# Expert threshold search with 16 candidates per expert on partitions, a compact tie step, 8 KB weight rows, and the first weight remainders on DVE

## The chip, the core and the metric

The kernel runs on one core of one Trainium2 chip. The metric is the device time of one execution, in microseconds (us); lower is better. TensorE (PE) multiplies matrices into PSUM, VectorE (DVE), ScalarE (ACT) and GpSimd (POOL) work elementwise, SyncE (SP) issues most of the transfers. POOL issues the table gathers.

## The reference, cut to what matters

The input is 8 sequences of 256 byte tokens. The model is one layer in three parts:

```
h = encode(byte embedding, gated mean of six hashed n-gram embeddings)        # 96 gathers of 128 rows
h = h + attention(layernorm(h))                                               # Taylor feature map, causal, 8 heads
x = layernorm(h).reshape(2048, 128)
probs = softmax(x @ Wr, axis=0)                   # over the 2048 tokens, for each of 8 experts
vals, idx = top_k(probs.T, 1024)                  # each expert takes its 1024 best tokens
out_e = gelu(selected @ W1 + b1) @ W2 + b2        # 128 -> 512 -> 128, per expert
h = h + scatter_add(vals * out_e)
```

The kernel does not gather tokens for an expert. It runs every expert over all 2048 tokens and multiplies the output by a weight per token, which is the probability where the token is among the expert's 1024, and 0 elsewhere. For this it needs each expert's 1024th largest probability exactly, and the rule for ties (the earlier token wins). It finds that threshold by a search over the bits of the float: 30 bits, from the top down, a digit at a time.

## The kernel before, in words

**Front.** Sequences are pipelined, n = 0 to 7. POOL issues twelve gathers a sequence (L443, L433); PE adds them up (`sum_rows`, L1076), encodes (`encode`, L1087 and L1088), and runs attention (`spread`, `scores`, `attend`, L1122 to L1154); DVE normalises (`moments` with `vareps` L753, `normalise`), weighs scores (L792), and in `tail_norm` normalises again for the router and the experts. `transpose_x2` (L1184) and `router` (L1193) end a sequence: eight logits for each token, on 8 partitions. After its last gather POOL forms the remainders of the weights of experts 0 and 1 (`low_weights`: w minus its rounded part, L457 and L459, all operands in SBUF) and clears the accumulator `acc` (L477, L478).

**Softmax.** When the logits of all sequences are there, DVE takes the maximum, ACT the exponential over 8 x 2048 with a running sum (L645), DVE divides (L896).

**Experts.** A step k = 4e + c is expert e on chunk c of 512 tokens; there are 32. In each step PE does `hidden` for the four quarters f of the hidden layer (three products each: high and low parts) and `output` of step k-1 (twelve products); ACT takes GELU twice per quarter (L618 rounded, L621 full); DVE forms the low part of each quarter (`low_hidden`, L866). PE's `hidden(k, f)` waits for `low_hidden(k-1, f)`, which frees its PSUM bank; `output(k-1)` waits for the four low parts of k-1.

**Held experts.** The outputs of experts 0 to 3 (steps 0 to 15) can't be weighed yet, since the search is going on beside them. ACT keeps them in SBUF (L661). From step 16 on, DVE in every step multiplies a held chunk by its weights (L1010, `held_part`), adds it (L1017), and weighs and adds the fresh output (L972, L981).

**Search.** At step 1 PE transposes the probabilities to 128 tokens x 8 experts per tile (`key`). Steps 2 to 11 each find one digit of 3 bits, for all experts at once: DVE compares each key with 7 candidates (L904, 128 x 896), counts over the 16 tiles (L911), PE adds up over the partitions (L1298), and DVE turns the counts into the next candidates (L916 to L928). This stands in DVE's queue around `low_hidden(k, 0)` and `(k, 1)`. Step 12 settles ties with a running sum over tiles, and the weights come out transposed at step 13 (`w_tr`). SP stores them in DRAM (64 KB) and loads each expert's 2048 weights back to all 128 partitions (`load_token_weights`, L355, 1 MB each, in runs of 512 bytes): five loads, of which the second (expert 0) is what step 16's L1010 waits for. Then come the weights W1 and W2 of experts 6, 7 and (unused) 0, each behind a wait for POOL's split of an earlier expert, and behind them the loads of experts 2, 6, 3 and 7; that of expert 2 is needed at step 24. All of these stand in SP's one queue in this order. POOL splits expert e+1 (L468 to L459) once `output` of expert e-1 is through.

## Time and profile before

| | us |
|---|---|
| median of 3 runs (395.59 to 398.09) | 397.34 |
| the profiled execution | 396.68 |
| its span | 394.9 |
| PE busy | 322.4 |
| DVE busy | 273.9 |
| ACT busy | 248.1 |
| POOL busy | 134.1 |

The span is the time from the first to the last instruction in the trace; the execution's own time is 1.78 us longer. Busy times are of the whole span, in which four stages follow each other: gathers and attention (0 to about 133), the rest of attention without gathers (to about 183), the search beside experts 0 to 3 (to about 262), and the remaining experts. A share of busy time says nothing about which engine bounds a stage; for that one reads what waits for what in that stage.

### The profile page before, as it was taken

The page shows a single profiled execution, that of the slowest core. Times are in us where ns is not written, and L with a number is a line of the kernel's source. Part 1 is how long each engine was busy: PE and PEld are TensorE (multiplying, and loading weights), DVE is VectorE, ACT ScalarE, POOL GpSimd, SP SyncE. Part 2 cuts the span into 40 slices and gives each one's busy share as a digit, 9 for nine tenths or more (in the row PEclk, how much of TensorE's full clock was granted, in tenths as well). Part 3 has the DMA queues.
Part 4 walks back from the last instruction along what each step waited for, and adds up shares of the span by engine and source line. Part 5 has one row for each costly group of instructions (what it writes and reads, how often), then busy time and mean ns, then how long its engine had stood idle before and what let it go on. Part 6 is the DMA issues. An engine that isn't in the chain of part 4 may idle for free.

```text
span 394.9 us, 5767 instructions
## 1 busy us (share of the span) xinstructions
PE 322.4 (82%) x1790; PEld 249.0 (63%) x1790; DVE 273.9 (69%) x645; ACT 248.1 (63%) x477; POOL 134.1 (34%) x166
## 2 busy tenths in 40 slices
PE   1166889879789768856898998999819999699996
PEld 0155667667567646534576776778617888478885
DVE  6803427576583958655799999984238899589995
ACT  1211455557454445777988888899906888648890
POOL 6777777777777910000004003030210040300400
PEclk9999899999998969996999999999968999979999
DMA  5411212112121220000000101005855744456103
GB/s 136 143 47 47 55 47 56 48 47 53 47 53 48 62 78 2 2 0 0 0 2 11 44 2 53 0 6 63 109 138 101 140 92 107 116 122 107 28 0 106
DMA packets 31783, 22.88 MB, mean 58 GB/s; under 512 B 2897, under 2 KB 29010, under 8 KB 31698
## 3 DMA queue, kind: packets, MB, share of 16 engines
q1 hardware_dynamic: 28690, 16.32, 19.6%
q0 software_dynamic: 3072, 6.30, 6.2%
q8 instruction: 11, 0.18, 0.2%
q14 instruction: 10, 0.08, 0.1%
HBM read 21.49 MB, written 1.11 MB: 57 GB/s over the span
## 4 chain that ended last, share of the span: by engine, by line
DVE 24%; POOL 20%; PE 19%; DMA 14%; issue 11%; ACT 5%; SPq 4%; POOLq 0%; DVEq 0%; ACTq 0%
POOL arena L433 16%; DMA w_bc<-weights_scratch 10%; DVE hid_lo L866 7%; DVE cnt L911 4%; PE psum L1197 4%; PE psum L1198 4%; PE psum L1199 4%; POOL arena L443 3%; DVE ge L904 3%; SPq L349 3%; DMA w_in<-in_w 3%; DVE vareps L753 2%; SPq L355 1%; ACT hid_hi L618 1%; ACT psum L621 1%
## 5 line engine op out<-in xcount | busy, mean ns | idle before, releaser
L618 ACT ACTIVATE hid_hi<-psum,b_e 128x512 fp32r<-128x512 f32 x128 | 90.3, 706 | 30.6 <-PE psum L1199 30.1
L866 DVE TENSOR_TENSOR hid_lo<-psum,hid_hi 128x512 fp32r<-128x512 f32 x128 | 85.3, 685 | 18.2 <-ACT psum L621 17.9
L433 POOL DMA_INDIRECT arena<-in_table,index_b x84 | 81.5, 971 | 29.1 <-issue 23.5
L621 ACT ACTIVATE psum<-psum,b_e 128x512 f32<-128x512 f32 x128 | 87.1, 680 | 0.0
L1197 PE MATMUL psum<-x_hi,w_hi 128*128 128x512 f32 x128 | 53.3, 416 | 15.3 <-DVE hid_lo L866 15.2
L468 POOL CAST w_hi<-w_in 128x512 fp32r<-128x512 f32 x7 | 4.3, 613 | 173.3 <-issue 81.8
L1197 PE MATMUL psum<-hid_hi,w_hi 128*128 128x512 f32 x128 | 52.9, 413 | 0.0
L1199 PE MATMUL psum<-x_lo,w_hi 128*128 128x512 f32 x128 | 51.9, 405 | 0.0
L1198 PE MATMUL psum<-x_hi,w_lo 128*128 128x512 f32 x128 | 51.8, 405 | 0.0
L1198 PE MATMUL psum<-hid_hi,w_lo 128*128 128x512 f32 x128 | 51.5, 402 | 0.0
L1199 PE MATMUL psum<-hid_lo,w_hi 128*128 128x512 f32 x128 | 51.2, 400 | 0.0
L1076 PE MATMUL psum<-arena 128*128 128x128 f32 x192 | 30.6, 320 | 23.0 <-DMA arena<-in_table,index_b 12.5
L1076 PEld LDWEIGHTS psum<-arena 128*128 128x128 f32 x192 | 27.9, 228 | 25.8 <-issue 20.3
L1197 PEld LDWEIGHTS psum<-x_hi,w_hi 128*128 128x128 f32 x128 | 24.6, 192 | 24.4 <-DVE hid_lo L866 17.8
L510 ACT ACTIVATE arena<-psum 128x384 f32<-128x384 f32 x64 | 27.7, 487 | 2.8 <-PE psum L1137 1.9
L1197 PEld LDWEIGHTS psum<-hid_hi,w_hi 128*128 128x128 f32 x128 | 25.3, 198 | 5.5
L1199 PEld LDWEIGHTS psum<-x_lo,w_hi 128*128 128x128 f32 x128 | 24.8, 194 | 6.1
L502 ACT ACTIVATE mean_t<-psum 128x128 f32<-128x128 f32 x16 | 4.4, 277 | 38.4 <-PE psum L1076 38.4
L1198 PEld LDWEIGHTS psum<-hid_hi,w_lo 128*128 128x128 f32 x128 | 25.2, 197 | 5.3
L1199 PEld LDWEIGHTS psum<-hid_lo,w_hi 128*128 128x128 f32 x128 | 24.9, 195 | 5.6
L1198 PEld LDWEIGHTS psum<-x_hi,w_lo 128*128 128x128 f32 x128 | 24.9, 194 | 5.1
L533 ACT ACTIVATE hid_hi<-psum 128x512 fp32r<-128x512 f32 x32 | 18.6, 597 | 14.1 <-PE psum L1123 13.7
(174 smaller groups left out, 541.2 us busy)
## 6 DMA issues: line engine op xcount, KB each, us to landing
w_bc<-weights_scratch SPq DMA_DIRECT2D x9, 1024.0 KB, 24.1
w_in<-in_w SPq DMA_DIRECT2D x18, 256.0 KB, 3.2
arena<-in_table,index_b POOLq DMA_INDIRECT x84, 2.5
out<-w_bc SPq DMA_DIRECT2D x4, 256.0 KB, 2.3
w_bc<-in_x_flat SPq DMA_DIRECT2D x1, 512.0 KB, 5.7
arena<-in_table,index POOLq DMA_INDIRECT x12
win_i<-in_windows SPq DMA_DIRECT2D x1, 64.0 KB, 1.8
encb<-in_enc_byte_t SPq DMA_DIRECT2D x1, 64.0 KB
```

The costliest lines, as they stand in the source:

```text
L349: sp.dma_start(w1_in[:, par, :], w1[bass.ds(e, 1), :, :].rearrange("a p f -> p (a f)"))\
L433: nc.gpsimd.indirect_dma_start(rows[:, par, c, :], None, table, bass.IndirectOffsetOnAxis(ap=index_b[:, par, c:c + 1], axis=0))\
L510: nc.scalar.activation(probs[:, g, j, :], ps_score(2 * g + j)[:, 0:3 * P], ACT.Square, bias=1.0, scale=0.25).then_inc(s["sq_ready"], 1)
L533: nc.scalar.activation(qk4[:, g, :, :], halves(psum[:, spread_bank(n, g), :]), ACT.Copy)\
L618: nc.scalar.activation(hid_hi[:, c % 2, f, :], ps_hid[f], ACT.Gelu, bias=b1_e[:, par, f:f + 1]).then_inc(s["hi_ready"], 1)
L621: nc.scalar.activation(ps_hid[f], ps_hid[f], ACT.Gelu, bias=b1_e[:, par, f:f + 1]).then_inc(s["hid_ready"], 1)
L866: V.tensor_tensor(hid_lo[:, c % 2, f, :], ps_hid[f], hid_hi[:, c % 2, f, :].bitcast(F32), ALU.subtract)\
L911: V.tensor_reduce(cnt[:], ge[:].rearrange("p j t e -> p j e t"), AX.X, ALU.add)\
L1076: ins = mm(ps_sums[a], rows[:, par, a * NG + k, :], gate_diag[:, a, k, :], start=k == 0, stop=k == NG - 1)
L1197: mm(o, wh, xh, start=first, stop=False)
L1198: mm(o, wl, xh, start=False, stop=False)
L1199: return mm(o, wh, xl, start=False, stop=last)
```

## The change

1. The router's weights are repeated 16 times (`wr_rep`), so the logits and probabilities stand on 128 partitions: 16 equal rows an expert.
2. A digit has 4 bits. Partition 16e + j tests candidate j of expert e: one operation compares the 2048 probabilities with the partition's candidate and counts (`count_reached`). PE adds the hits of an expert's partitions with a 0/1 matrix (`same`), and gets the digit. Eight digits, at steps 1 to 8, ties at step 9. The matmul of the counts stands behind three quarters of `output` and no longer behind one.
3. The tie step works on a 128 x 128 copy (`key_c`), which SP stores and loads through DRAM once the probabilities are there. There is no transposition before or after.
4. The weights lie in DRAM as 8 rows of 8 KB, and are loaded to the partitions as such.
5. The remainders of experts 0 and 1 are formed by DVE in `front_only`, behind `values(0)`. POOL builds `same` and `earlier` after the gathers, when seven sequences' logits are copied, and clears `acc` when all are.

```diff
-DIGIT = 3
-CANDS = (1 << DIGIT) - 1
+DIGIT = 4
+CANDS = 1 << DIGIT
+PLACES = tuple(max(KEY_BITS - DIGIT * (n + 1), 0) for n in range(-(-KEY_BITS // DIGIT)))
...
-        scratch = nc.dram_tensor("weights_scratch", (TILES, EXPERTS, P), F32, kind="Internal").ap()
+        scratch = nc.dram_tensor("weights_scratch", (EXPERTS, TILES * P), F32, kind="Internal").ap()
+        key_scratch = nc.dram_tensor("key_scratch", (EXPERTS, TILES * P), F32, kind="Internal").ap()
...
-        logits_t = w_bc[0:EXPERTS, 1, 0, :]
-        probs_t = w_bc[0:EXPERTS, 1, 1, :]
+        logits_t = w_bc[:, 1, 0, :]
+        probs_t = w_bc[:, 1, 1, :]
+        reached = w_bc[:, 0, 1, :]
...
+        ps_digit = psum[:, 4, 0:1]
+        ps_before = psum[:, 3, 0:1]
...
+        SEARCH_STEPS = {1 + n: n for n in range(len(PLACES))}
+        TIES_STEP = 1 + len(PLACES)
...
             def load_token_weights(kind, e, par):
-                sp.dma_start(w_bc[:, kind, par, :].rearrange("p (t q) -> p t q", q=P),
-                             scratch[:, bass.ds(e, 1), :].rearrange("t a q -> t (a q)")
-                             .partition_broadcast(P)).then_inc(wbc_landed[kind][par], 16)
+                sp.dma_start(w_bc[:, kind, par, :], scratch[e, :].partition_broadcast(P))\
+                    .then_inc(wbc_landed[kind][par], 16)
...
+
+            sp.wait_ge(s["pt_ready"], 1)
+            sp.dma_start(key_scratch, probs_t[0:P:CANDS, :]).then_inc(s["key_stored"], 16)
+            sp.wait_ge(s["key_stored"], 16)
+            sp.dma_start(key_c[:], key_scratch.rearrange("e (t q) -> (e t) q", q=P))\
+                .then_inc(s["key_landed"], 16)
...
-            sp.wait_ge(s["wt_ready"], 1)
-            sp.dma_start(scratch.rearrange("t e q -> (t e) q"), w_tr[:]).then_inc(s["w_stored"], 16)
+            sp.wait_ge(s["w_ready"], 1)
+            sp.dma_start(scratch.rearrange("e (t q) -> (e t) q", q=P), w_c[:]).then_inc(s["w_stored"], 16)
             sp.wait_ge(s["w_stored"], 16)
...
+            pool.wait_ge(s["log_ready"], BATCH)
+            sel_link = Chain("sel_chain")
+            nc.gpsimd.memset(same[:], 1.0)
+            nc.gpsimd.memset(earlier[:], 1.0).then_inc(sel_link.sem, 1)
+            for m in (same, earlier):
+                view = m[:].rearrange("p (e j) -> p e j", j=CANDS)
+                pool.wait_ge(sel_link.sem, sel_link.next())
+                nc.gpsimd.affine_select(out=view, in_=view, compare_op=ALU.is_ge, fill=0.0, base=0,
+                                        pattern=[[-CANDS, EXPERTS], [0, CANDS]], channel_multiplier=1)\
+                    .then_inc(sel_link.sem, 1)
+                pool.wait_ge(sel_link.sem, sel_link.next())
+                nc.gpsimd.affine_select(out=view, in_=view, compare_op=ALU.is_ge, fill=0.0, base=CANDS - 1,
+                                        pattern=[[CANDS, EXPERTS], [0, CANDS]], channel_multiplier=-1)\
+                    .then_inc(sel_link.sem, 1)
+            pool.wait_ge(sel_link.sem, sel_link.next())
+            nc.gpsimd.affine_select(out=earlier[:], in_=earlier[:], compare_op=ALU.is_ge, fill=0.0,
+                                    base=-1, pattern=[[1, P]], channel_multiplier=-1)\
+                .then_inc(s["sel_ready"], 1)
+
...
-            for par in range(2):
-                low_weights(par, par)
 
             middle = TILES * P // 2
+            pool.wait_ge(s["log_ready"], BATCH + 1)
             nc.gpsimd.memset(acc[:, 0:middle], 0.0).then_inc(s["acc_ready"], 2)
             nc.gpsimd.memset(acc[:, middle:], 0.0).then_inc(s["held_added"], 2)
-            pool.wait_ge(s["o_mm"], 2 * BATCH)
             nc.gpsimd.memset(held_at(HELD_STEPS - 1), 0.0).then_inc(s["held_zero"], 1)
...
+            act.wait_ge(s["in_ffn"], 48)
+            nc.scalar.activation(wr_rep[:], wr[:].unsqueeze(2).to_broadcast([P, EXPERTS, CANDS]), ACT.Copy)\
+                .then_inc(s["wr_ready"], 1)
...
+            def low_weights(par):
+                dve.wait_ge(s["whi_ready"], 2 * (par + 1))
+                V.tensor_tensor(w1_lo[:, par, :], w1_in[:, par, :], w1_hi[:, par, :].bitcast(F32),
+                                ALU.subtract)
+                V.tensor_tensor(w2_lo[:, par, :, :], w2_in[:, par, :, :],
+                                w2_hi[:, par, :, :].bitcast(F32), ALU.subtract).then_inc(s["w_split"], 1)
...
                 values(0)
+                for par in range(2):
+                    low_weights(par)
...
-            for j in range(CANDS):
-                V.memset(digits[:, j:j + 1], (j + 1) << (KEY_BITS - DIGIT))
-                V.memset(cand[:, j, :], (j + 1) << (KEY_BITS - DIGIT))
+            V.tensor_copy(cand_id[:], row_id[:]).then_inc(link.sem, 1)
+            dve.wait_ge(link.sem, link.next())
+            V.tensor_scalar(cand_id[:], cand_id[:], CANDS - 1, None, ALU.bitwise_and).then_inc(link.sem, 1)
+            dve.wait_ge(link.sem, link.next())
+            V.tensor_copy(cand_f[:], cand_id[:]).then_inc(link.sem, 1)
+            for n, place in enumerate(PLACES):
+                V.tensor_scalar(steps_at[:, n:n + 1], cand_id[:], place, None, ALU.logical_shift_left)
+            V.tensor_scalar(cand[:], cand_id[:], PLACES[0], None, ALU.logical_shift_left)
+            V.tensor_scalar(thr_next[:], cand_id[:], PLACES[1], None, ALU.logical_shift_left)
+            dve.wait_ge(link.sem, link.next())
+            V.tensor_scalar(counted[:, 0:1], cand_f[:], 1.0, None, ALU.is_ge).then_inc(link.sem, 1)
+            dve.wait_ge(link.sem, link.next())
+            V.tensor_scalar(counted[:, 1:2], cand_f[:], float(1 << (PLACES[-2] - PLACES[-1])),
+                            counted[:, 0:1], ALU.is_lt, ALU.mult).then_inc(link.sem, 1)
+            dve.wait_ge(link.sem, link.next())
             dve.wait_ge(s["exp_ready"], 1)
...
+            def count_reached(n):
+
+                if n == 0:
+                    dve.wait_ge(s["pt_ready"], 1)
+                V.tensor_scalar(reached, probs_t, cand[:].bitcast(F32), None, ALU.is_ge, ALU.add,
+                                accum_out=cnt[:]).then_inc(link.sem, 1)
                 dve.wait_ge(link.sem, link.next())
...
+                last = n == len(PLACES) - 1
+                V.tensor_scalar(hit[:], cnt[:], float(CAP), counted[:, last:last + 1], ALU.is_ge, ALU.mult)\
+                    .then_inc(s["hit_ready"], 1)
+
+            def take_digit(n):
+
+                dve.wait_ge(s["digit_mm"], n + 1)
+                V.tensor_scalar(digit[:], ps_digit, float(1 << PLACES[n]), None, ALU.mult)\
                     .then_inc(link.sem, 1)
                 dve.wait_ge(link.sem, link.next())
-                V.tensor_tensor(cand[:], digits[:].unsqueeze(2).to_broadcast([P, CANDS, EXPERTS]),
-                                thr[:].unsqueeze(1).to_broadcast([P, CANDS, EXPERTS]), ALU.bitwise_or)\
+                V.tensor_tensor(cand[:], digit[:], thr_next[:], ALU.bitwise_or)
+                V.tensor_tensor(thr[:], digit[:], thr[:], ALU.bitwise_or).then_inc(link.sem, 1)
+                dve.wait_ge(link.sem, link.next())
+                if n + 2 < len(PLACES):
+                    V.tensor_tensor(thr_next[:], thr[:], steps_at[:, n + 2:n + 3], ALU.bitwise_or)\
+                        .then_inc(link.sem, 1)
+                    dve.wait_ge(link.sem, link.next())
+
...
+            def count_ties():
+                thr_f = thr[:].bitcast(F32)
+                dve.wait_ge(s["key_landed"], 16)
+                V.tensor_scalar(gt[:], key_c[:], thr_f, None, ALU.is_gt, ALU.add, accum_out=n_row[:, 0:1])\
+                    .then_inc(link.sem, 1)
+                V.tensor_scalar(eq[:], key_c[:], thr_f, None, ALU.is_equal, ALU.add,
+                                accum_out=n_row[:, 1:2]).then_inc(link.sem, 1)
+                dve.wait_ge(link.sem, link.next() + 1)
+                link.next()
+                V.tensor_copy(n_row_bf[:], n_row[:]).then_inc(s["ties"], 1)
+                V.tensor_tensor_scan(eq_cum[:], ones[:], eq[:], 0.0, ALU.mult, ALU.add)
+                V.tensor_tensor(gt[:], gt[:], key_c[:], ALU.mult).then_inc(link.sem, 1)
+                dve.wait_ge(link.sem, link.next())
+                V.tensor_tensor(eq[:], eq[:], key_c[:], ALU.mult).then_inc(link.sem, 1)
+                dve.wait_ge(link.sem, link.next())
+
+            def token_weights():
+                dve.wait_ge(s["ties_mm"], 1)
+                V.tensor_scalar(need_eq[:], ps_before, -1.0, float(CAP), ALU.mult, ALU.add)\
                     .then_inc(link.sem, 1)
                 dve.wait_ge(link.sem, link.next())
...
+                V.scalar_tensor_tensor(out=w_c[:], in0=eq_cum[:], scalar=need_eq[:], in1=eq[:],
+                                       op0=ALU.is_le, op1=ALU.mult).then_inc(link.sem, 1)
                 dve.wait_ge(link.sem, link.next())
...
+                V.tensor_tensor(w_c[:], w_c[:], gt[:], ALU.add).then_inc(s["w_ready"], 1)
...
                 if k in SEARCH_STEPS:
-                    pe.wait_ge(s["cnt_ready"], k - KEY_STEP)
-                    mm(ps_cnt, ones_bf[:], cnt[:], start=True, stop=True).then_inc(s["cnt_mm"], 1)
+                    if k == 1:
+                        pe.wait_ge(s["sel_ready"], 1)
+                    pe.wait_ge(s["hit_ready"], k)
+                    mm(ps_digit, same[:], hit[:], start=True, stop=True).then_inc(s["digit_mm"], 1)
                 if k == TIES_STEP:
-                    pe.wait_ge(s["cnt_ready"], k - KEY_STEP)
                     pe.wait_ge(s["ties"], 1)
-                    mm(ps_cnt[:, 0, :], ones_bf[:], cnt[:, 0, :], start=True, stop=True)
-                    mm(ps_rank, before[:], eq_bf[:], start=True, stop=False)
-                    mm(ps_rank, ones_bf[:], eq_cum_bf[:], start=False, stop=True)\
+                    mm(ps_before, same[:], n_row_bf[:, 0:1], start=True, stop=False)
+                    mm(ps_before, earlier[:], n_row_bf[:, 1:2], start=False, stop=True)\
                         .then_inc(s["ties_mm"], 1)
...
+                    if f == 2 and searching is not None:
...
-                        searching = k if straight and k > KEY_STEP else None
+                        searching = k if straight else None
+                        if straight and k == 2:
+                            pe.wait_ge(s["log_ready"], BATCH + 1)
```

Three places in the queues, as they are before and after the change.

DVE, a search step before (L904 to L928 count and form the digit, L866 is `low_hidden`):

```order
L904 TENSOR_TENSOR ge<-key,cand 128x896
L911 TENSOR_REDUCE cnt<-ge 128x56
L866 TENSOR_TENSOR hid_lo<-psum,hid_hi 128x512 x2
L916 TENSOR_SCALAR digits<-digits 128x7
L918 TENSOR_SCALAR hit<-psum 128x56
L921 TENSOR_REDUCE digit<-hit 128x8
L924 SCALAR_TENSOR_TENSOR thr<-digit,thr 128x8
L928 TENSOR_TENSOR cand<-digits,thr 128x56
L866 TENSOR_TENSOR hid_lo<-psum,hid_hi 128x512 x2
```

and with the change (L897 is now `low_hidden`):

```order
L945 TENSOR_SCALAR w_bc,cnt<-w_bc,cand 128x2048
L949 TENSOR_SCALAR hit<-cnt,counted 128x1
L897 TENSOR_TENSOR hid_lo<-psum,hid_hi 128x512 x2
L955 TENSOR_SCALAR digit<-psum 128x1
L958 TENSOR_TENSOR cand<-digit,thr_next 128x1
L959 TENSOR_TENSOR thr<-digit,thr 128x1
L962 TENSOR_TENSOR thr_next<-thr,steps_at 128x1
L897 TENSOR_TENSOR hid_lo<-psum,hid_hi 128x512 x2
```

Two passes over 896 columns and five small ones have become one over 2048 and five over one column.

POOL, from the last gathers on, before:

```order
L433 DMA arena<-in_table,index_b 128x128 x12
L448 REGISTER_ALU
L448 COMPARE_AND_BRANCH
L457 TENSOR_TENSOR w_lo<-w_in,w_hi 128x512
L459 TENSOR_TENSOR w_lo<-w_in,w_hi 128x512
L457 TENSOR_TENSOR w_lo<-w_in,w_hi 128x512
L459 TENSOR_TENSOR w_lo<-w_in,w_hi 128x512
L477 MEMSET acc 128x1024
L478 MEMSET acc 128x1024
L480 MEMSET arena 128x512
```

and with the change:

```order
L436 DMA arena<-in_table,index_b 128x128 x12
L451 REGISTER_ALU
L451 COMPARE_AND_BRANCH
L459 MEMSET same 128x128
L460 MEMSET earlier 128x128
L464 AFFINE_SELECT same<-same 128x128
L468 AFFINE_SELECT same<-same 128x128
L464 AFFINE_SELECT earlier<-earlier 128x128
L468 AFFINE_SELECT earlier<-earlier 128x128
L472 AFFINE_SELECT earlier<-earlier 128x128
L498 MEMSET acc 128x1024
L499 MEMSET acc 128x1024
```

The four remainders are gone from here; seven small passes stand in their place, behind a wait for the logits.

DVE, the end of `front_only` and the start of sequence 1, with the change:

```order
L800 TENSOR_TENSOR qk_lo<-psum,qk_hi 128x512
L807 COPY v_a<-psum 128x16x16
L858 TENSOR_TENSOR w_lo<-w_in,w_hi 128x512
L860 TENSOR_TENSOR w_lo<-w_in,w_hi 128x512
L858 TENSOR_TENSOR w_lo<-w_in,w_hi 128x512
L860 TENSOR_TENSOR w_lo<-w_in,w_hi 128x512
L767 BN_STATS stats<-psum 128x6 x2
```

Before, the statistics of sequence 1 (L745, now L767) came right behind the copy of the values (L785, now L807).

## Rows read from the trace of the kernel before

**Rows 1.** The page, its chain that ended last, by engine.

```profile
DVE 24%; POOL 20%; PE 19%; DMA 14%; issue 11%; ACT 5%; SPq 4%; POOLq 0%; DVEq 0%; ACTq 0%
```

**Rows 2.** Waits: who waited for whom, total us, times, longest us.

```profile
DVE held_part L1010 <- DMA w_bc<-weights_scratch: 15.1, 2, 10.7
```

**Rows 3.** DVE in order of time, end of the gathers: start us, duration us.

```profile
134.23 5.98 DVE L753 TENSOR_SCALAR vareps<-mv 128x2 f32<-128x2 f32 x1
```

**Rows 4.** POOL in order of time, behind its last gather.

```profile
133.47 1.28 POOL L457 TENSOR_TENSOR w_lo<-w_in,w_hi 128x512 fp32r<-128x512 f32 x1
...
139.24 0.94 POOL L478 MEMSET acc<- 128x1024 f32 x1
```

**Rows 5.** PE in order of time, sequences 4 and 5 at the same places.

```profile
122.33 0.86 PE L1154 MATMUL psum<-arena,v_a 128*32 128x256 f32 x16
...
125.66 0.39 PE L1087 MATMUL psum<-encn,mean_t 128*128 128x128 f32 x2
...
135.18 1.57 PE L1076 MATMUL psum<-arena 128*128 128x128 f32 x12 [0.58 <-DMA arena<-in_table,index_b]
...
142.14 1.51 PE L1154 MATMUL psum<-arena,v_a 128*32 128x256 f32 x16
...
147.32 0.39 PE L1087 MATMUL psum<-encn,mean_t 128*128 128x128 f32 x2
```

**Rows 6.** DVE in order of time, softmax, search and step 16.

```profile
186.49 1.27 DVE L896 TENSOR_SCALAR w_bc<-w_bc,rsum 8x2048 f32<-8x2048 f32 x1
...
193.25 1.09 DVE L904 TENSOR_TENSOR ge<-key,cand 128x896 bf16<-128x896 f32 x1
...
200.60 1.74 DVE L911 TENSOR_REDUCE cnt<-ge 128x56 bf16<-128x896 bf16 x1
...
204.06 0.17 DVE L924 SCALAR_TENSOR_TENSOR thr<-digit,thr 128x8 int32<-128x8 int32 x1
204.26 0.22 DVE L928 TENSOR_TENSOR cand<-digits,thr 128x56 int32<-128x56 int32 x1
...
204.52 1.29 DVE L866 TENSOR_TENSOR hid_lo<-psum,hid_hi 128x512 fp32r<-128x512 f32 x2
...
205.72 1.08 DVE L904 TENSOR_TENSOR ge<-key,cand 128x896 bf16<-128x896 f32 x1
...
256.06 0.28 DVE L936 TENSOR_TENSOR eq_bf<-key,thr 128x128 bf16<-128x128 f32 x1
...
281.66 0.69 DVE L866 TENSOR_TENSOR hid_lo<-psum,hid_hi 128x512 fp32r<-128x512 f32 x1 [0.47 <-ACT psum L621]
```

**Rows 7.** Groups by form: count, busy us, mean ns of one, idle before.

```profile
L792 DVE SCALAR_TENSOR_TENSOR arena<-arena,tri 128x512 f32<-128x512 f32 x32 | 21.9, 686 | 5.9 <-ACT arena L510 5.6
...
L831 DVE TENSOR_REDUCE mx_seq<-w_bc 8x1 f32<-8x256 f32 x4 | 1.6, 404 | 4.8 <-ACT w_bc L544 4.8
```

**Rows 8.** DVE in order of time, the held products (first one of a step).

```profile
305.12 0.68 DVE L1010 TENSOR_TENSOR held_part<-arena,w_bc 128x512 f32<-128x512 f32 x1
...
310.66 0.68 DVE L1010 TENSOR_TENSOR held_part<-arena,w_bc 128x512 f32<-128x512 f32 x1
...
342.88 1.70 DVE L1010 TENSOR_TENSOR held_part<-arena,w_bc 128x512 f32<-128x512 f32 x1 [4.36 <-DMA w_bc<-weights_scratch]
...
383.81 0.68 DVE L1010 TENSOR_TENSOR held_part<-arena,w_bc 128x512 f32<-128x512 f32 x1
```

**Rows 9.** Windows: length, busy of PE, PEld, DVE, ACT, POOL, granted PE clock, DMA share, GB/s.

```profile
290.00:292.00 2.00, 0.00 (x0) 0.00 (x0) 0.00 (x0) 0.00 (x0) 0.00 (x0) 0.50 0.55 148
```

**Rows 10.** SP's queue in order of time: issue start us, us.

```profile
265.56 0.33 SPq L370 DMA_DIRECT2D weights_scratch<-w_tr  x1
267.10 34.50 SPq L355 DMA_DIRECT2D w_bc<-weights_scratch  x5
...
327.34 27.09 SPq L355 DMA_DIRECT2D w_bc<-weights_scratch  x4
```

**Rows 11.** The page, DMA issues: KB each, us to landing.

```profile
w_bc<-in_x_flat SPq DMA_DIRECT2D x1, 512.0 KB, 5.7
```

154 lines of the change are left out of this document (36 added, 118 removed).

## The prediction

> **What bounds the kernel now.** I read the chain that ended last first. It is shared by DVE (24%), POOL (20%), PE (19%) and transfers (14%) [rows 1]: four stages, each with its own limit. Up to about 133 us POOL's gathers set the pace, and the change leaves them alone. Then I read the waits. The one that no stage can excuse is DVE's on the broadcast weights: L1010 waited 15.1 us in two places [rows 2], 4.36 of them at step 24 [rows 8], so 10.7 at step 16. Last I read three stretches in order of time.
>
> Behind the gathers, one small DVE operation takes 5.98 us for 256 values, from 134.23 to 140.21 [rows 3]. Over the same time POOL runs its four remainders and two clearings, back to back, from 133.47 to 140.18 [rows 4]. DVE ends when POOL ends. PE had its sums done at 135.18 + 1.57 = 136.75 and started attention's second half at 142.14 [rows 5], and then ran slowly: the same sixteen products took 0.86 us a sequence earlier, now 1.51 [rows 5]. From there to the next encode it took 147.32 - 142.14 = 5.18 us, a sequence earlier 125.66 - 122.33 = 3.33 [rows 5].
>
> In the search, DVE is the limit: from 193.25 to 256.06 ten digits, 6.28 us each [rows 6]. A step that DVE does not hold up takes 5.54 us (310.66 - 305.12) [rows 8], which is PE's 24 products.
>
> At step 16, DVE had its two quarters done at 281.66 + 0.69 = 282.35 [rows 6] and waited for the weights; at step 24 again. PE stopped, and its clock fell to 0.50 (1.2 GHz) [rows 9]. What both stalls cost, clock included: L1010 of step 31 starts at 383.81 [rows 8]; fifteen steps at 5.54 to 5.6 behind 282.35 would put it at 365.5 to 366.4. Middle: **17.9 us**.
>
> **The change, part by part.** All sums are against the profiled execution: span 394.9, its own time 396.68, 0.66 below the median of 397.34.
>
> *First remainders to DVE.* They go behind `values(0)`, where DVE waits for the second sequence's rows, which POOL is still gathering; four operations of the kind L866 (0.6 to 0.69 each [rows 6]) are 2.6 us there. That work has cover as long as DVE's idle time there is longer than 2.6 us; if it were not, PE's next encode would wait for `moments` by the difference, and the gathers, a sequence ahead, would still not. I cost it at 0. At 134 us POOL is now idle, so the small operation should take its usual time, under 0.3 us. PE then can go on at 136.75, plus about 0.4 for the transposes of x: 137.2 in place of 142.14, and to the next encode 3.33 in place of 5.18, since PE has not stood still and keeps its clock. Gain 4.9 + 1.9 = **6.8 us**. The chain behind it (divisions, normalisation, last scores) is as before.
>
> *Small parts of the front.* The router's matmul gives 128 rows in place of 8 with the same 256 columns: 0. The logits' copy, the exponential and L896 keep their columns per partition: 0. Repeating Wr is one ACT operation while ACT waits for weights: 0. DVE's set-up of candidates (sixteen operations of one column, at most 0.2 each where one waits for the other [rows 6], else less, about 2 us) lies beside ACT's exponential of 2048 columns, which it can just fill: 0 to 0.5. `key_c` goes out and back while the search runs, and is needed 45 us later: 0. On SP it stands before the weights of experts 4 and 5, which wait for POOL much longer: 0. `same` is built in seven passes; even at the 1.28 us of a pass four times as wide [rows 4] they are 9 us, behind a wait that opens well before the maximum: 0.
>
> *The search.* One step of DVE: count, hit, two low parts, digit, candidate, threshold, next threshold, two low parts. The trace has no counting pass of 2048 columns. Lower bound: L896, the same kind of operation on as many columns without a sum, 1.27 us [rows 6]. Upper: the rate of L911, 1.74 us for 896 strided columns [rows 6], which gives 4.0. Between them the reduction L831 (256 columns, 0.404) and L792 (512 columns, 0.686) [rows 7], both one column after the other: 1.10 ns a column more, so 0.686 + 1536 x 1.10 = 2.4 us. I take 2.4, since a running sum is a reduction over contiguous columns, as L831 is. A dependent small operation is 0.20 from start to start (204.06 to 204.26), two low parts 1.20 (204.52 to 205.72) [rows 6]. Sum: 2.4 + 0.2 + 1.2 + 0.2 + 0.1 + 0.2 + 0.2 + 1.2 = 5.7 us, without the next threshold 5.5. PE wants 5.54, so DVE still leads, barely. PE's matmul of the hits comes 21 of 24 products into its step, 0.2 us behind DVE's hit, and DVE reaches the digit a low part later: no wait is added.
>
> The Trainium skill ("SBUF — State Buffer", section "Who interferes with whom") says that `tensor_scalar` enters a two-port mode, but not in the form that also writes its accumulator. By that rule L896 is no guide to the count, and the one-column-a-cycle price stands; by L896's 1.27 the steps would be PE's 5.54 and the sum 1 us lower. No row shows the accumulating form on DVE.
>
> Before: first count at 193.25, ties at 256.06. Now: probabilities at 186.49 + 1.27 = 187.8 [rows 6]; step 1 counts until 190.2, its hit 190.4, four low parts and the digit until 193.5. So step 2 starts at 193.5, as late as before, but with one digit found (the key step is gone). Seven more digits, five at 5.7 and two at 5.5: 39.5, ties at 233.0, step 9. The tie step has two passes with sums, a scan, two products and three short ones over 128 columns, about 2.9 us, with four low parts 5.3, under PE's 5.54. From step 9 on PE leads: step 16 is seven steps of 5.57 later, 272.0, and its L1010 another 3.1 behind (two quarters through PE, ACT and DVE): 275.1 against 282.35. Gain **7.2 us**.
>
> *The broadcasts.* The weights are ready near 237; store until 239 (before: 265.56 to 267.10 [rows 10]). L1010 needs the second load at 275, 36 us later. Before, five loads held SP for 34.5 us [rows 10], and the second landed with 293.05 - 267.10 = 26 at most (282.35 + 10.7). Even so slow it now lands at 265. The 8 KB rows have one like them: x for the one-hots, 512 KB in 5.7 us [rows 11], so 11.4 per MB at worst. The first stall goes. The second load group was late because SP's queue was: it was issued at 327.34 and its first piece came with 342.88, 15.5 us [rows 8, 10]. Now SP is free, and the group waits for POOL's split of expert 6: output of step 19 is through about 2 us behind step 20's L1010 (275.1 + 22.3 = 297.4), and the split is four passes of at most 1.28 [rows 4], so issue at 304.5, needed at step 24's L1010, 319.7: 15.2 us. At the old pace that just misses by 0.3, at x's pace it lands 4 us early. I take no stall. Gain **17.9 us**.
>
> **Sum**: 6.8 + 7.2 + 17.9 = 31.9. Span 363.0, own time 364.8; set against the median, 365.4. Forecast **365 us**.
>
> **Rivals.**
>
> *A. Counting is as slow as L911.* At 4.0 us the steps are 7.3, eight steps 1.6 longer: 13 us, 378. For it: nothing but that the sum is written apart. Against: L911 reads with a stride. Chance 7%.
>
> *B. POOL's late passes stop DVE in the softmax.* The clearing of `acc` moves from 138 us to right behind the last logits, where DVE does its maximum, sign and set-up. If one-column operations stop as L753 did, DVE stands for two clearings at 0.94 [rows 4] and a short one, up to 2.4 us, on the path: 367.5. For it: what POOL did to L753 [rows 3, 4]. The trace shows no one-column operation beside POOL, so this stays open. [...] Chance 15%.
>
> *C. The second stall stays.* If the loads of experts 2 and 6, issued together, share the engines so that the first lands after 20 us, step 24 waits about 5 us and pays the low clock, another 3: 373. Against: x's pace. Chance 10%.
>
> *D. The stall at 134 us is not POOL's.* Then the front keeps its 6.8: 372. Against: both ends agree to 0.03 us. Chance 4%.
>
> *E. Slower than before.* Each load now gives every partition one piece, read from the same 8 KB row. If they queued on it, one behind another, two loads must land in 36 us for step 16. The change turns slower when the stalls exceed 32 us beyond cover, that is with more than 34 us a load in place of at most 11.4; at 50 us a load, step 16 waits 64 us and the time is near 429. x has the same form (64 partitions read one row), so I give it 2%.
>
> *F. The change does not do what it says*: steps stay at PE's pace but the search's digit waits for PE behind the third quarter; DVE then stands 0.5 us a step, 4 us: 369. Chance 5%.
>
> **Numbers.** The forecast (counts between 1.27 and 2.6 us, no stalls) has 57%, its own range 362 to 368. The range that should hold it 8 times in 10 is 360 to 374: it takes in B, C, D and F, each with what lies around it, and leaves out A, E and what I have not seen. A measurement of this kernel can tell about 1% from no change. Faster by over 1%: 0.96. Within 1%: 0.02. Slower by over 1%: 0.02.
>
> **What would show it.** Right: L775 (was L753) near 0.2 us in every sequence; encode of sequence 7 near 140.6; the count near 2.4 us, digits 5.7 apart, ties near 226 (233 less 6.8); no wait of L1034 for `w_bc`; PE clock at 1.00 from 190 to the end. Wrong: a count near 4 us or near 1.3; a DVE operation of over 1 us beside the clearings near 177; a wait of L1034 at step 24; broadcasts that land after 20 us.

## The result, and the profile after

The changed kernel took **367.18 us** (median of 4 runs, 364.59 to 368.00), the kernel before 397.03 on the same chip (median of 4): ratio **0.9239, 95% interval 0.9184 to 0.9294**. The forecast was 365, range 360 to 374. The profiled execution had a span of 365.2 us and a time of 367.01.

First the page of the kernel after: busy time by engine, then the chain that ended last, then the broadcasts (KB each, us to landing).

```profile
PE 313.9 (86%) x1770; PEld 247.7 (68%) x1770; DVE 260.3 (71%) x625; ACT 248.2 (68%) x478; POOL 131.2 (36%) x166
...
PE 50%; POOL 25%; issue 11%; DVE 8%; ACT 4%; DMA 1%; POOLq 0%; DVEq 0%; ACTq 0%
...
w_bc<-weights_scratch SPq DMA_DIRECT2D x9, 1024.0 KB, 6.8
```

In [rows 1] DVE led with 24% and transfers had 14%. Now PE has half of the chain and transfers 1%: POOL's gathers, then PE, and little between. Of the waits of [rows 2] none is left.

The place of [rows 3] and [rows 5], in the kernel after. DVE in order of time, then PE (start us, duration us, idle before in brackets):

```profile
135.66 0.17 DVE L775 TENSOR_SCALAR vareps<-mv 128x2 f32<-128x2 f32 x1
```

```profile
136.61 1.58 PE L1095 MATMUL psum<-arena 128*128 128x128 f32 x12 [0.58 <-DMA arena<-in_table,index_b]
138.34 0.86 PE L1173 MATMUL psum<-arena,v_a 128*32 128x256 f32 x16
...
141.58 0.39 PE L1106 MATMUL psum<-encn,mean_t 128*128 128x128 f32 x2
```

The stall of 5.98 us is gone, the sixteen products run at 0.86 us and not 1.51, and the encode starts 5.74 us earlier (147.32 before), although PE's last sums start 1.43 later than in [rows 5]. From those sums to the encode it was 147.32 - 135.18 = 12.14 us and is now 141.58 - 136.61 = 4.97.

The last add of h, the end of the front, on DVE, before and after:

```profile
176.66 0.42 DVE L816 TENSOR_TENSOR h<-h,psum 128x256 f32<-128x256 f32 x1 [0.77 <-PE psum L1178]
```

```profile
171.99 0.42 DVE L838 TENSOR_TENSOR h<-h,psum 128x256 f32<-128x256 f32 x1 [1.72 <-PE psum L1197]
```

The softmax, the first counts and the ties, on DVE, as in [rows 6]:

```profile
178.93 0.15 DVE L921 CAST cand_id<-row_id 128x1 int32<-128x1 f32 x1
...
181.44 1.29 DVE L939 TENSOR_SCALAR w_bc<-w_bc,rsum 128x2048 f32<-128x2048 f32 x1
182.76 2.35 DVE L945 TENSOR_SCALAR_CACHE_REDUCE w_bc<-w_bc,cand 128x2048 f32<-128x2048 f32 x1
...
188.32 2.34 DVE L945 TENSOR_SCALAR_CACHE_REDUCE w_bc<-w_bc,cand 128x2048 f32<-128x2048 f32 x1
...
194.78 2.34 DVE L945 TENSOR_SCALAR_CACHE_REDUCE w_bc<-w_bc,cand 128x2048 f32<-128x2048 f32 x1
...
200.44 2.34 DVE L945 TENSOR_SCALAR_CACHE_REDUCE w_bc<-w_bc,cand 128x2048 f32<-128x2048 f32 x1
...
228.54 0.33 DVE L970 TENSOR_SCALAR_CACHE_REDUCE gt<-key_c,thr 128x128 f32<-128x128 f32 x1
...
229.19 1.19 DVE L976 CAST n_row_bf<-n_row 128x2 bf16<-128x2 f32 x1
...
230.63 1.31 DVE L978 TENSOR_TENSOR gt<-gt,key_c 128x128 f32<-128x128 f32 x1
```

And POOL over the clearings and over the ties:

```profile
178.18 0.95 POOL L498 MEMSET acc<- 128x1024 f32 x1 [7.69 <-ACT w_bc L564]
...
229.06 1.29 POOL L479 TENSOR_TENSOR w_lo<-w_in,w_hi 128x512 fp32r<-128x512 f32 x1
230.31 1.48 POOL L481 TENSOR_TENSOR w_lo<-w_in,w_hi 128x512 fp32r<-128x512 f32 x1
```

The count takes 2.35 us. The second count starts 5.56 us behind the first, the third 6.46 behind that, and the next four are 5.66 apart. A cast of one column beside POOL's clearing takes 0.15. At the ties a cast of two columns takes 1.19 and a product of 128 columns 1.31, and each ends just behind one of POOL's passes.

Last SP's queue and the held products of steps 16 and 31, for [rows 8, 10]:

```profile
235.93 38.73 SPq L358 DMA_DIRECT2D w_bc<-weights_scratch  x5
...
300.17 18.69 SPq L358 DMA_DIRECT2D w_bc<-weights_scratch  x4
```

```profile
271.18 0.68 DVE L1034 TENSOR_TENSOR held_part<-arena,w_bc 128x512 f32<-128x512 f32 x1
...
354.11 0.68 DVE L1034 TENSOR_TENSOR held_part<-arena,w_bc 128x512 f32<-128x512 f32 x1
```

No held product waits for either group of loads. (The first group holds SP for 38.73 us because its last load waits 36.5 us for DVE to be done with a buffer, not because the transfers are slow.) The fifteen steps between the two products take 82.93 us, 5.53 each. Before, the same stretch would have begun at 282.35, had there been no wait, and ended at 383.81: 101.46 us.

### The profile page after: what moved, and what is told of

Read it like the earlier page. It is cut to its first block, busy times and chain, and to the rows that moved or that the text cites. A ratio compares the mean times of both kernels' runs of the same rounds, so it can differ in the third digit from the quotient of the medians.

```text
span 365.2 us, 5712 instructions
## 1 busy us (share of the span) xinstructions
PE 313.9 (86%) x1770; PEld 247.7 (68%) x1770; DVE 260.3 (71%) x625; ACT 248.2 (68%) x478; POOL 131.2 (36%) x166
## 4 chain that ended last, share of the span: by engine, by line
PE 50%; POOL 25%; issue 11%; DVE 8%; ACT 4%; DMA 1%; POOLq 0%; DVEq 0%; ACTq 0%
POOL arena L436 21%; PE psum L1216 15%; PE psum L1218 15%; PE psum L1217 15%; POOL arena L446 3%; DVE hid_lo L897 1%; DVE arena L814 1%; PE psum L1173 1%; DMA arena<-in_table,index_b 1%; PE psum L1141 1%; DVE w_bc L945 1%; ACT w_bc L667 1%; DMA win_i<-in_windows 1%; POOL index_b L428 1%; ACT hid_hi L638 1%
## 5 line engine op out<-in xcount | busy, mean ns | idle before, releaser
L897 DVE TENSOR_TENSOR hid_lo<-psum,hid_hi 128x512 fp32r<-128x512 f32 x128 | 85.4, 686 | 22.5 <-ACT psum L641 22.2
L1216 PE MATMUL psum<-hid_hi,w_hi 128*128 128x512 f32 x128 | 50.9, 398 | 0.0
L1217 PE MATMUL psum<-hid_hi,w_lo 128*128 128x512 f32 x128 | 50.1, 391 | 0.0
L1218 PE MATMUL psum<-hid_lo,w_hi 128*128 128x512 f32 x128 | 50.1, 391 | 0.0
L1095 PEld LDWEIGHTS psum<-arena 128*128 128x128 f32 x192 | 27.1, 222 | 25.9 <-issue 17.1
L1218 PEld LDWEIGHTS psum<-hid_lo,w_hi 128*128 128x128 f32 x128 | 24.1, 188 | 5.3
L553 ACT ACTIVATE hid_hi<-psum 128x512 fp32r<-128x512 f32 x32 | 18.5, 597 | 13.4 <-PE psum L1142 13.0
L1216 PEld LDWEIGHTS psum<-hid_hi,w_hi 128*128 128x128 f32 x128 | 24.1, 188 | 5.1
L814 DVE SCALAR_TENSOR_TENSOR arena<-arena,tri 128x512 f32<-128x512 f32 x32 | 22.0, 688 | 7.5 <-ACT arena L530 7.3
```

Of the source, the lines that this page charges most:

```text
L553: nc.scalar.activation(qk4[:, g, :, :], halves(psum[:, spread_bank(n, g), :]), ACT.Copy)\
L814: V.scalar_tensor_tensor(out=d, in0=d, scalar=1.0, in1=tri[:].rearrange("p a q -> p (a q)").unsqueeze(1).to_broadcast([P, 2, 2 * P]), op0= ...
L897: V.tensor_tensor(hid_lo[:, c % 2, f, :], ps_hid[f], hid_hi[:, c % 2, f, :].bitcast(F32), ALU.subtract)\
L1095: ins = mm(ps_sums[a], rows[:, par, a * NG + k, :], gate_diag[:, a, k, :], start=k == 0, stop=k == NG - 1)
L1216: mm(o, wh, xh, start=first, stop=False)
L1217: mm(o, wl, xh, start=False, stop=False)
```

## The experiments

The change has three parts that can be done apart: the first remainders on DVE, wide rows (8 KB) for the broadcasts, and the search with compact ties, early broadcasts and late clearings. Seven of the kernels below are, with the kernel before, the eight combinations of the three. The others price what stayed open. All ratios are to the kernel before on the same chip.

### e1: the first remainders alone

```diff
 # kernel before; POOL, behind the gathers
-            for par in range(2):
-                low_weights(par, par)
...
 # DVE, which gets a low_weights of its own; front_only, behind values(0)
+                for par in range(2):
+                    low_weights(par)
```

> The kernel before, in which only the first remainders move: w1_lo and w2_lo of experts 0 and 1 are computed by DVE right behind its first per-sample stage, and no longer by POOL behind its gathers; POOL's clearings stay in their place, in front of the masks. Theory of the prediction (DVE's 5.98 us at vareps is the shared port with POOL's remainders and clearings; PE, which waits for the row statistics, ends later by as much): vareps comes down to below 1.5 us, the encode of sequence 7 starts 4 to 6 us earlier, and the kernel takes 391 to 393 us instead of 397. How much of the stall goes also prices the clearings, which POOL now does right behind its gathers: if they hold DVE by themselves, vareps keeps 1 to 2 us and the kernel takes 393. Rival (the stall is not POOL's; the remainders only stood beside it): vareps stays near 6 us and the time stays at 397, or becomes 399 if DVE's four passes of 0.7 us delay the first stages.

Measured: 389.05 us against 394.11, ratio 0.9866 [0.9827, 0.9905]: 5.3 us, give or take 1.5. DVE, then POOL, behind the gathers of e1:

```profile
133.94 0.17 DVE L750 TENSOR_SCALAR vareps<-mv 128x2 f32<-128x2 f32 x1
...
134.58 2.19 DVE L758 TENSOR_SCALAR xn<-h,mv,rstd 128x128 f32<-128x128 f32 x2
```

```profile
134.75 0.98 POOL L474 MEMSET acc<- 128x1024 f32 x1
135.64 0.98 POOL L475 MEMSET acc<- 128x1024 f32 x1
```

The rival (not POOL's) is out. The clearings, left in place, hold DVE by themselves: the two xn operations take 2.19 us where two such take 0.60 without POOL beside them, and end (136.77) with the second clearing (136.62). PE hardly notices: from its last sums (136.51) to the encode (141.56) it takes 5.05 us here, 4.97 in the changed kernel.

The broadcasts are untouched in e1, and so it shows both stalls a second time, at steps 16 and 24, and the product of step 31:

```profile
287.42 0.69 DVE L1016 TENSOR_TENSOR held_part<-arena,w_bc 128x512 f32<-128x512 f32 x1 [10.39 <-DMA w_bc<-weights_scratch]
...
376.29 0.68 DVE L1016 TENSOR_TENSOR held_part<-arena,w_bc 128x512 f32<-128x512 f32 x1
```

From 287.42 - 10.39 = 277.03 to 376.29 it takes 99.26 us, where the kernel before took 101.46 in the same stretch.

### e4: the changed kernel, remainders back on POOL

The reverse of e1's edit, in the changed kernel; the clearings stay late.

> The changed kernel, in which only the first remainders go back to POOL, behind its gathers; the clearings stay late, behind the masks. Theory of the prediction (DVE is held for the whole of POOL's burst): vareps takes 4.0 to 4.5 us instead of 0.17, the encode of sequence 7 starts 4 us later, and the kernel takes 371 to 372 us, 4 to 5 more than the changed kernel. As the four small passes also leave DVE near 38 us, the gathers may end up to 1 us earlier, which would take that much off the loss. Rival (the stall came of the clearings): vareps stays below 1 us and the time at 367.

Measured: 369.60 us against 394.11, ratio 0.9362 [0.9318, 0.9407]. The changed kernel, run again, has 0.9246 (e8), so the loss is about 4.6 us. DVE and POOL of e4:

```profile
134.27 4.50 DVE L778 TENSOR_SCALAR vareps<-mv 128x2 f32<-128x2 f32 x1
```

```profile
133.82 1.28 POOL L460 TENSOR_TENSOR w_lo<-w_in,w_hi 128x512 fp32r<-128x512 f32 x1
...
137.49 1.25 POOL L462 TENSOR_TENSOR w_lo<-w_in,w_hi 128x512 fp32r<-128x512 f32 x1
```

One DVE operation waits out POOL's four passes, from 134.27 to 138.77; the last pass ends at 138.74. With e1 DVE's stall of the kernel before is priced in two: 4.50 - 0.17 = 4.3 for the remainders, 2.19 - 0.60 = 1.6 for the clearings, together 5.9 (5.98 - 0.17 = 5.8 before). That is DVE's time; what of it reached PE is another question (e1, e10).

### e2: wide rows alone

```diff
 # kernel before
-        scratch = nc.dram_tensor("weights_scratch", (TILES, EXPERTS, P), F32, kind="Internal").ap()
+        scratch = nc.dram_tensor("weights_scratch", (EXPERTS, TILES * P), F32, kind="Internal").ap()
...
-                sp.dma_start(w_bc[:, kind, par, :].rearrange("p (t q) -> p t q", q=P),
-                             scratch[:, bass.ds(e, 1), :].rearrange("t a q -> t (a q)")
-                             .partition_broadcast(P)).then_inc(wbc_landed[kind][par], 16)
+                sp.dma_start(w_bc[:, kind, par, :], scratch[e, :].partition_broadcast(P))\
+                    .then_inc(wbc_landed[kind][par], 16)
...
-            sp.dma_start(scratch.rearrange("t e q -> (t e) q"), w_tr[:]).then_inc(s["w_stored"], 16)
+            sp.dma_start(scratch.rearrange("e (t q) -> t e q", q=P), w_tr[:]).then_inc(s["w_stored"], 16)
```

> The kernel before, in which only the layout of the weights' scratch changes: one expert's weights lie in one row of 8 KB, and each broadcast reads that row, instead of 16 runs of 512 bytes for each partition. The search, the ties and their place stay, so that the broadcasts are still issued near 266 us. Theory 1 (the width of the runs alone was what the two waits of L1010 for w_bc cost): the first pair lands 9 to 12 us after its issue, and the second group of four before it is wanted; both waits go, and the kernel takes 378 to 381 us. Theory 2 (the late issue is half of it): the first pair still lands behind the 282 us at which step 16 wants it, a wait of 3 to 6 us stays there and lowers PE's clock behind it, and only the second wait goes: 386 to 390 us. Rival E of the prediction (128 reads of one 8 KB row queue up on it): a broadcast takes more than 20 us and the kernel more than 400.

Measured: 377.45 us against 394.11, ratio 0.9588 [0.9550, 0.9626]: 16.2 us. Theory 1 is borne out. SP's queue in e2, and the page's row of the broadcasts:

```profile
266.00 18.16 SPq L355 DMA_DIRECT2D w_bc<-weights_scratch  x5
...
309.62 18.67 SPq L355 DMA_DIRECT2D w_bc<-weights_scratch  x4
```

```profile
w_bc<-weights_scratch SPq DMA_DIRECT2D x9, 1024.0 KB, 6.7
```

Issued as late as before (266.00; 267.10 in [rows 10]), neither group is waited for.

### e3: the changed kernel with narrow rows

The reverse of e2's edit, in the changed kernel.

> The changed kernel, in which only the layout of the weights' scratch goes back to 16 runs of 512 bytes for each partition. The earlier search and the compact ties stay, so that the broadcasts are issued near 235 us. Theory 1 (the early issue alone is enough for the first wait): the first four or five broadcasts land 25 to 35 us later, before 271 us where step 16 begins, and no wait is seen there; the second group of four, issued near 300 us, takes 24 to 27 us where it has some 20, so that a wait of 1 to 7 us stands near step 24: 368 to 376 us. Theory 2 (the width of the runs carries the gain): both waits come back, 380 to 385 us. If neither wait comes, the time is 367, and the wide rows are worth nothing in this kernel.

Measured: 366.33 us against 394.11, ratio 0.9303 [0.9268, 0.9338]. Against the changed kernel's 0.9246 that is 0.0057 more, less than the two intervals leave open. The page's row of the broadcasts and SP's queue in e3:

```profile
w_bc<-weights_scratch SPq DMA_DIRECT2D x9, 1024.0 KB, 23.8
```

```profile
235.38 38.19 SPq L358 DMA_DIRECT2D w_bc<-weights_scratch  x5
...
299.06 26.69 SPq L358 DMA_DIRECT2D w_bc<-weights_scratch  x4
```

A load takes three and a half times as long (23.8 against 6.8 us), and no held product waits: the second group, issued at 299.06, is in time for step 24 at 314.30. PE is busy for all of 240 to 340 us. Of the theories here, "neither wait comes" is what happened: the wait of 1 to 7 us at step 24 that I expected is absent. One other product of DVE on the weights waits 1.0 us, and PE does not notice.

### e12: the search alone

The changed kernel with the reverse edits of e1 and e2 together.

> The changed kernel without the two other parts: the first remainders are again POOL's, behind its gathers, and the weights' scratch again has 16 runs of 512 bytes for each partition; only the search, the compact ties and the later clearings are left of the change. Theory (either half of the broadcast's change removes both waits, so that the wide rows are worth nothing beside the early issue): 0.936 to 0.942, 371 to 373 us where the kernel before takes 396, and the 17.9 us of the waits are gone by the search's earlier ties alone. Rival (the narrow rows are close to too late in the experiment that had them, and with a front that ends 4 to 5 us later the broadcasts, issued 4 to 5 us later too, miss step 24): a wait of 1 us or more stands in front of step 24, PE's clock falls behind it, and the time is 376 to 380.

Measured: 370.39 us against 394.83, ratio 0.9391 [0.9344, 0.9438]: 24.0 us. Step 24 in e12, on DVE:

```profile
317.59 0.69 DVE L1029 TENSOR_TENSOR held_part<-arena,w_bc 128x512 f32<-128x512 f32 x1 [0.37 <-DMA w_bc<-weights_scratch]
```

This is the edge that the prediction named ("at the old pace that just misses by 0.3"): issue at 301.97, wait 0.37 us, and PE does not notice. The rival with a wait of 1 us or more is out.

Why does an early issue help at step 24, whose loads form the second group? They stand in SP's queue behind a wait for POOL's split of expert 6, and in the kernel before that split was itself waiting for its input:

```profile
321.68 0.61 POOL L468 CAST w_hi<-w_in 128x512 fp32r<-128x512 f32 x1 [34.00 <-DMA w_in<-in_w]
```

SP had sent for that input (W1 and W2) from 301.64 on, behind the first five slow loads. So the second group was issued 327.34 - 316.27 = 11.1 us behind step 20's held product. In e12, with loads of the same kind issued earlier, the split waits for PE and not for its input, and it is 301.97 - 294.95 = 7.0, as in the changed kernel (300.17 - 293.18). Those 4 us are nearly the whole of the old wait of 4.36.

### e10: all but the search

The kernel before with the edits of e1 and e2.

> The kernel before with two of the three parts of the change: the first remainders on DVE in its front, and the weights' scratch in rows of 8 KB. The search, the ties with their late broadcasts, and the clearings in front of the masks stay as before. The wide rows alone gave a ratio of 0.9588, the remainders alone 0.9866. Theory (the two pay at different places and add up): 0.9454, which is 374 to 375 us where the kernel before takes 396, and the search with the later clearings is then worth 0.021 or 8 us, of which the forecast's 7.2 are the search and 1 to 3 the clearings. Rival (an earlier front does not reach the end, since the broadcasts, not PE, set when step 16 begins): the time is that of the wide rows alone, 380 us, and the search is worth 13.

Measured: 372.34 us against 394.83, ratio 0.9437 [0.9394, 0.9480]; the theory said 0.9454. The search is worth 0.9437 - 0.9246 = 0.019, 7.5 us, give or take 2.6. The two traces split it: from the last add of h on DVE to the first held product of step 16 e10 takes 276.90 - 171.79 = 105.11 us, the changed kernel run again (e8) 269.07 - 170.90 = 98.17, **6.9 us** less. Against the first profile of the changed kernel (271.18 - 171.99 = 99.19) it is 5.9. Step 16 of e10, then of e8:

```profile
276.90 0.68 DVE L1015 TENSOR_TENSOR held_part<-arena,w_bc 128x512 f32<-128x512 f32 x1
```

```profile
269.07 0.68 DVE L1034 TENSOR_TENSOR held_part<-arena,w_bc 128x512 f32<-128x512 f32 x1
```

The clearings, which e10 still has behind the gathers, hold a DVE operation of two columns here:

```profile
134.67 1.10 DVE L749 TENSOR_SCALAR vareps<-mv 128x2 f32<-128x2 f32 x1
```

From its last sums (135.58) to the encode (141.03) PE takes 5.45 us, in e8 4.96: the clearings cost 0.5 on the path here, and 0.1 in e1. The last adds of e10 and e8 differ by 0.9, but the changed kernel's own two profiles differ there by 1.1, so no more than this can be read.

### e8: the changed kernel again

> The changed kernel itself, unedited, to have it on the same chip as the three kernels beside it. The kernel before took 394 us on the chip of the first four experiments and 397 on that of the first comparison. If the ratio holds (0.924), the changed kernel takes 364 to 365 us here when the kernel before takes 394; then narrow rows (0.930 in their experiment) cost 1 to 3 us although no wait for them was seen in PE's row, and the remainders on POOL (0.936) cost 4 to 5. Rival: the true ratio lies nearer to 0.929, and the two experiments stand 0 and 3 us above it.

Measured: 365.91 us against 396.26, ratio 0.9246 [0.9197, 0.9295]: the ratio holds. Its profiled span was 363.1, and it met the ties at 226.43 and step 16 at 269.07, where the first profile had 228.54 and 271.18. So 2 us in the position of a row is chance between two executions of the same program, here on two chips. In this profile PE waited 3.02 us for the first hit, its clock stayed at 1.00 in 184 to 190 us, and the third count came 5.55 us behind the second, not 6.46.

### e6: POOL's split behind the ties

```diff
+                    if isinstance(i, int) and e == 2:
+                        pool.wait_ge(s["w_ready"], 1)
```

> The changed kernel, in which POOL's split of expert 3's weights waits until the ties step has its weights, so that it no longer runs beside it. Theory (the ties step took 7.0 us and not the 5.3 of the forecast because POOL's passes held two of DVE's: the cast 1.19 us, the product 1.31 us): the ties step takes 5.4 to 5.8 us, the broadcasts are issued 1.3 us earlier, and the end moves by 0 to -1.5 us, as PE has no idle time there any more. Rival (the ties step is long for its own chain of small operations): it stays at 7 us and nothing changes.

Measured: 365.53 us against 396.26, ratio 0.9210 [0.9174, 0.9247]. DVE at the ties of e6:

```profile
226.73 0.17 DVE L978 CAST n_row_bf<-n_row 128x2 bf16<-128x2 f32 x1
...
227.15 0.27 DVE L980 TENSOR_TENSOR gt<-gt,key_c 128x128 f32<-128x128 f32 x1
...
230.11 0.16 DVE L987 TENSOR_SCALAR need_eq<-psum 128x1 f32<-128x1 f32 x1 [1.05 <-PE psum L1318]
```

The cast falls from 1.19 to 0.17 and the product from 1.31 to 0.27: the split was the cause of both. Half of it comes back as a wait of 1.05 us for PE. The step with its four low parts takes 6.1 us, not the 5.4 to 5.8 expected and not 7.0. In the time, -0.4 us by the medians, nothing can be told.

### e7: the search one step later

```diff
-        SEARCH_STEPS = {1 + n: n for n in range(len(PLACES))}
+        SEARCH_STEPS = {2 + n: n for n in range(len(PLACES))}
...
```

The ties and PE's waits for the hits move with it.

> The changed kernel, in which each step of the search and the ties stand one expert step later (steps 2 to 9 and 10, not 1 to 8 and 9). Theory: in step 1 PE waits 3.65 us for the first count, since the softmax ends just before it; behind that wait its clock falls and step 2 waits 0.8 us for PE. One step later the first count is done when PE comes to it: the wait of 3.65 us goes, the clock near 187 us stays at 1.00, and the kernel takes 1 to 4 us less. Rival (DVE is the bound of those steps, and the wait only moves into PE's wait for hid_lo one step on): less than 0.5 us is gained. The broadcasts are issued some 5.5 us later and still in time in either case.

Measured: 364.52 us against 396.26, ratio 0.9203 [0.9165, 0.9240]; 1.4 us under the changed kernel by the medians, and the intervals overlap. PE's wait for the first hit in the changed kernel's first profile:

```profile
185.51 0.16 PE L1312 MATMUL psum<-hit,same 128*128 128x1 bf16 x1 [3.65 <-DVE hit L949]
```

It is gone in e7, where PE waits 2.06 us for `hid_lo` in front of 183.38 instead. Step 16 is at 268.42, 0.65 before e8's. Between the two theories this stays open.

### e9: the remainders in late idle time

```diff
-                for par in range(2):        # front_only, near 38 us
-                    low_weights(par)
+                if isinstance(n, int) and BATCH - 3 <= n < BATCH - 1:
+                    low_weights(n - (BATCH - 3))     # body, before maximum(n - 1)
```

> The changed kernel, in which DVE's four passes of the first remainders move from the front (near 38 us, beside POOL's gathers) to its idle time before two maxima of the last sequences (near 140 and 153 us, where DVE was idle 1.54 and 1.19 us and POOL has nothing left to do). Theory: two-input passes of DVE hold POOL's gathers as POOL's hold DVE; the gathers ended at 134.9 us with the passes beside them and at 133.2 to 133.8 in the kernels that had them on POOL. They now end near 133.4, PE's last sums with them, and the kernel takes 1.0 to 1.5 us less than the changed kernel. Rival (the passes cost the gathers nothing, the later end is chance of the DMAs): gathers end near 134.9 as before, and the time is the same, or 0.5 us more where the two passes exceed the idle time at 153 us.

Measured: 364.94 us against 396.26, ratio 0.9195 [0.9159, 0.9231]; 1.0 us under the changed kernel by the medians, not resolved. POOL near 38 us, first of the changed kernel (its DVE passes run from 37.60 to 40.10), then of e9 (none beside it):

```profile
37.69 0.64 POOL L428 COPY index_b<-index 128x12 int32 x1
39.14 1.20 POOL L436 DMA_INDIRECT arena<-in_table,index_b  x1 [0.81 <-POOL index_b L428]
```

```profile
36.97 0.21 POOL L428 COPY index_b<-index 128x12 int32 x1
37.99 0.97 POOL L436 DMA_INDIRECT arena<-in_table,index_b  x1 [0.81 <-POOL index_b L428]
```

So DVE's two-input passes do hold POOL here, by 0.43 + 0.23 = 0.7 us in this profile and 0.4 in e8's; in all eight profiles with these passes POOL loses 0.4 to 0.7 us beside them, and in the other six nothing. The rest of the gathers' later end is within their scatter: in eight profiles with these passes in front the last gather ends between 133.4 and 134.9 us, in six without them between 133.1 and 134.3.

### e5: the count without its sum

```diff
+            V.memset(cnt[:], 1.0)
...
-                V.tensor_scalar(reached, probs_t, cand[:].bitcast(F32), None, ALU.is_ge, ALU.add,
-                                accum_out=cnt[:]).then_inc(link.sem, 1)
+                V.tensor_scalar(reached, probs_t, cand[:].bitcast(F32), None, ALU.is_ge)\
+                    .then_inc(link.sem, 1)
```

> The changed kernel, in which the comparison of the search has no sum beside it: each step compares all 2048 probabilities with its candidates, but what is counted is a constant 1, so that the threshold and the weights are not the reference's; all other work stays. Theory (the sum makes the pass run at 1.14 ns a column, 2.35 us, where a comparison alone runs at about half of that as the other one-input passes in fp32 do): the pass takes 1.2 to 1.4 us, each step shortens by 0.9 to 1.1 us while DVE sets its length, and the kernel takes 1 to 4 us less, less than 8 times 1 us, since from step 3 on PE has no idle time. Rival (the sum costs nothing, 2.35 us is the rate of a comparison with a scalar from SBUF): 2.3 us and no change.

This kernel leaves out the sum: a constant 1 stands in for the count, and its thresholds are not the reference's. Measured: 364.78 us against 394.83, ratio 0.9257 [0.9214, 0.9300]: no gain. DVE in one step of e5:

```profile
202.69 1.32 DVE L946 TENSOR_SCALAR w_bc<-w_bc,cand 128x2048 f32<-128x2048 f32 x1
...
206.50 0.16 DVE L956 TENSOR_SCALAR digit<-psum 128x1 int32<-128x1 f32 x1 [1.04 <-PE psum L1313]
```

The comparison alone takes 1.28 to 1.32 us, so the sum costs about 1.05. But DVE then waits 0.8 to 1.0 us for the digit from PE in every step from the third on, and those steps stay 5.4 to 5.9 apart. The theory was right about the pass and wrong about the time: PE's step has nearly the length of DVE's with the sum.

### e11: the three small edits together

Edits of e6, e7 and e9 in one kernel.

> The changed kernel with three edits that were run one by one: the first remainders in DVE's idle time before two late maxima (ratio to the kernel before 0.9195), POOL's split of expert 3 behind the ties (0.9210) and the search one step later (0.9203), where the changed kernel itself had 0.9246 on that chip. Theory (they pay at three places: the end of the gathers, the ties step, the wait at step 1): 0.912 to 0.916, 361 to 363 us. Rival (each of the three only showed chance in the runs, or they give back the same idle time of PE): 0.919 to 0.921, 364 to 365 us.

Measured: 364.42 us against 394.83, ratio 0.9247 [0.9201, 0.9293]. The theory (0.912 to 0.916) fell: this is the changed kernel's ratio. The profiled span was 361.1, the shortest of all, and step 16 came at 267.10, 2.0 before e8's, but the runs spread from 362.69 to 367.17. I have no version that is shown to beat the changed kernel.

## Why the prediction was right

The eight combinations, as ratios to the kernel before (R remainders, W wide rows, S search):

| | without S | with S |
|---|---|---|
| neither | 1 | 0.9391 |
| R | 0.9866 | 0.9303 |
| W | 0.9588 | 0.9362 |
| R and W | 0.9437 | 0.9246 and 0.9239 |

In the first pair of profiles the span falls by 394.9 - 365.2 = 29.7 us, and it falls in three places: 4.67 up to the last add of h (176.66 to 171.99), 6.50 from there to where step 16 wants its weights (282.35 - 176.66 = 105.69; 271.18 - 171.99 = 99.19), and 18.53 from there to step 31 (101.46; 82.93). Behind step 31 the two are equal. The forecast had 6.8, 7.2 and 17.9. So the 2.2 us that it was short are the front's, and the other two errors nearly cancel.

**Remainders and clearings off DVE's back, forecast 6.8 us: 7.2 at the place itself, about 5 in the time.** From PE's last sums to the encode the gain is 12.14 - 4.97 = 7.2 us, so the mechanism was right and its size nearly so. But less arrived: the remainders alone give 5.3 us (e1; 4.6 in the changed kernel), and the clearings add 0.1 (e1) to 0.5 (e10) on PE's path once the remainders are gone. Two things took the rest. The sums themselves started 1.43 us later, which the prediction had costed at 0; part of that is the other direction of the block, DVE's passes holding POOL's gathers by 0.4 to 0.7 us (e9), and the rest is within the scatter of the gathers' end. And of the 5.74 us at the encode 4.67 were left at the last add of h. Between the two the clock took its share: the products in front of that add (L1197, before L1178) take 1.22 us, before 0.71. Windows of the kernel after, then of the kernel before, at about the same place of the program (length, busy time of PE, PEld, DVE, ACT, POOL, granted clock, DMA share, GB/s):

```profile
169.00:173.00 4.00, 3.47 (x12) 2.23 (x10) 1.88 (x5) 2.91 (x7) 1.28 (x4) 0.57 0.00 0
```

```profile
175.00:178.50 3.50, 1.85 (x10) 1.07 (x8) 2.22 (x8) 3.01 (x6) 0.00 (x0) 1.00 0.00 0
```

PE had waited 2.32 us for DVE in front of the first window, 2.08 in front of the second; the clock went to its low level (1.2 GHz) after the one and stayed at 2.4 after the other. In e8 it fell at this place too (0.50 in 171 to 173 us).

**Search, forecast 7.2 us: 7.5 by the ratios, 5.9 to 6.9 by the rows.** The count was forecast at 2.4 us and took 2.35, the step at 5.7 and took 5.66 where PE's clock stayed up. The Trainium skill ("SBUF — State Buffer", section "Who interferes with whom") leaves the accumulating form out of the two-port mode; the traces agree, with 2.35 us for it and 1.28 for the same comparison without the sum (e5). Two details were off. "No wait is added" failed at step 1: PE waited 3.65 us for the first hit, its clock was 0.57 in 186 to 190 us, and DVE waited 0.81 us for PE's digit in the step behind it; in e8 the wait was 3.02, the clock stayed at 1.00 and no digit was waited for there, which is most of the 1.0 us between the two row readings. And the ties took 7.0 us, not 5.3: without POOL's split beside them they take 6.1 (e6), and the rest is a wait for PE that the forecast did not have. What a step can give is bounded by PE: e5 takes 1.05 us off DVE and gives nothing, so DVE's 6.28 could fall to PE's 5.53 and no further.

**Broadcasts, forecast 17.9 us: right, for a reason that I gave half.** Both waits went. What the two stalls cost varies with the execution: 101.46 - 82.93 = 18.5 us in the first pair of profiles, 99.26 - 82.93 = 16.3 in e1's, and the wide rows alone give 16.2 us [14.7, 17.7]. The forecast lies between them. The search with its early ties alone gives 24.0. Their sum would be 40, and the two together, without the remainders (e4), give 25.1: each removes the same two waits, the second one because the early issue also brings the second group forward by 4 us (e12). The prediction worked out that step 16 would be safe at the old pace and that step 24 would miss by 0.3; e12 shows 0.37. So in the changed kernel the wide rows carry little of the gain: 0.003 with the remainders on POOL (e12 to e4), 0.006 with them on DVE (e3 to e8), 1 to 2 us that the intervals cannot tell from none. What they do is leave room: of the 15.2 us between issue (300.17) and need (315.37) at step 24 a wide load takes 6.8, a narrow one nearly all (15.6 in e12).

**The rivals.** A (a count at 4 us) and E (wide rows queue up) fell to single rows: 2.35 us, 6.8 us. B (clearings stop the small operations) fell too: L921 takes 0.15 us beside L498. D fell to e1 and e4. C and F did not come: no wait at step 24, and the digit waits for PE 0.81 us in step 2 and 0.21 in step 8, not 0.5 in each.

The end came 2.2 us later than the sum (365.2 against 363.0); e8's profile of the same program ended at 363.1. The residue is within what two executions differ by.

## What to carry to other kernels

Before adding up two remedies, ask whether they remove the same wait: earlier issue and a faster transfer each sufficed here, and the second was worth next to nothing once the first was in. Shortening the engine that leads a step pays only down to the next engine's step, here from 6.28 to about 5.6 us; another 1.05 us off DVE's bought nothing. A DVE operation on a few values that takes several us beside a burst of POOL's is waiting for POOL. The cure is to move POOL's work: what is left of the burst holds whichever DVE operation comes next, as the clearings did in e1.

## What the hardware showed that I had not expected

- Of DVE's operations with one tensor input (scalar arithmetic and casts), those of one column are not blocked and those of more are, beside the same work of POOL's. Beside its clearings one column takes the usual 0.15 us, two columns take 1.10 where 0.17 is usual (e10), and 128 columns wait too (e1). Beside its subtractions two columns take 4.50 (e4) and 1.19 us, and one column takes 0.22, as it does with POOL idle (at 185.15 and 190.70). The count, which also writes its sum, is not blocked either: at 206.10 it takes 2.34 us with POOL's subtractions beside it. This is the hit behind that count, on DVE, and POOL at the same time, in the kernel after:

```profile
208.48 0.22 DVE L949 TENSOR_SCALAR hit<-cnt,counted 128x1 bf16<-128x1 f32 x1
```

```profile
207.68 1.30 POOL L481 TENSOR_TENSOR w_lo<-w_in,w_hi 128x512 fp32r<-128x512 f32 x1
```

  The Trainium skill ("Vector Engine (DVE) Microarchitecture Reference", section "Performance modes") wants, for the two-port modes, the outermost dimension longer than one to be even, or odd and equal in source and destination. One column has no such dimension, and the traces agree: 0.15 and 0.22 us beside POOL.
- A blocked operation may wait for a whole burst: four passes back to back in e4, four and two clearings in the kernel before [rows 3, 4]. At the ties of the changed kernel it came through between two of POOL's passes. Why in one place and not in the other stays open.
- The block works both ways: DVE's passes lengthen POOL's index copy from 0.21 to 0.64 us and a gather from 0.97 to 1.20 (e9), and in e7 a gather from 0.94 to 1.42.
- Broadcasts of 1 MB took 6.4 to 6.8 us (medians) in rows of 8 KB and 22.9 to 24.1 in runs of 512 bytes, whether the first was issued near 235 or near 266 us.
